# Retention's moments folded by TENSOR_REDUCE on VectorE with the square on ScalarE, and a new order where retention hands over to attention

### What is the reference?

```python
# x: (16, 512, 128)
x = x + layernorm(retention(layernorm(x)))       # q, k, v 128x128; scores * decay @ v
x = x + layernorm(transformer(layernorm(x)))     # 2 layers, 8 heads of 64, window 64

def retention(x, Wq, bq, Wk, bk, Wv):
    q = x @ Wq.T + bq ; k = x @ Wk.T + bk ; v = x @ Wv.T
    D = where(i >= j, 0.96875 ** (i - j), 0)
    return ((q @ k.T) * D) @ v

def layer(x, ...):
    q, k, v = split(shift_token(x) @ wqkv)       # then l2norm, scales, rotary
    x = x + local_attention(q, k, v) @ wo
    return x + gated_gelu_ffn(layernorm(shift_token(x)))
```

### Which lines change?

The fold's subtraction, its sums, the variance and the bias are written as TENSOR_REDUCE over interleaved columns of one tile `r_st` (and `r_nb`); the square of the difference becomes a ScalarE activation, and so does the copy of the first chunk state. The copy of the sums for GpSimd goes. In the last sequences the order on every engine changes: VectorE's part of tiles 1 and 2 comes one `ret` later, tile 2 and tile 3 are no longer split in two, GpSimd takes parts of them between parts of `ret(n)`, and the last sequence has its scores in bank 3 and its states in bank 4. The core of the diff:

```diff
+        def score_bank(r):
+
+            return 5 if r < SEQS - 1 else 3
+
+        def state_bank(r):
+
+            return 6 if r < SEQS - 1 else 4
+
+        def kinds(n):
+
+
+            return slice(0 if n < SEQS else TILES, TILES if n < 3 else 3 * TILES)
...
             for n in range(RET_LAST):
-                ret(n)
-                if n == SEQS - 1:
-                    step(Tile(0, 0, 1))
-                if SEQS < n <= SEQS + 3:
-                    step(Tile(0, 0, n - SEQS + 1))
+                if n == SEQS:
+                    sums(Tile(0, 0, 0))
+                    ret(n)
+                    scale(Tile(0, 0, 0))
+                    last_norm(n)
+                    add(n)
+                elif n == SEQS + 2:
+                    sums(Tile(0, 0, 1))
+                    add(n - 1)
+                    scale(Tile(0, 0, 1))
+                    normalise_p(Tile(0, 0, 0), 0)
+                    ret(n)
+                    normalise_p(Tile(0, 0, 0), 1)
+                    last_norm(n)
+                    sums(Tile(0, 0, 2))
+                    add(n)
+                    scale(Tile(0, 0, 2))
+                    normalise_p(Tile(0, 0, 1), 0)
+                    normalise_p(Tile(0, 0, 1), 1)
+                else:
+                    ret(n)
+                    if n > SEQS:
+                        last_norm(n)
+                if n == SEQS + 3:
+                    step(Tile(0, 0, 4))
...
+            def squared_diff(n):
+
+                j = kinds(n)
+                act.wait_ge(diff_ready, n + 1)
+                if n > 1:
+                    act.wait_ge(var_ready, n - 1)
+                nc.scalar.activation(r_st[:, n % 2, j, 4], r_diff[:, j], ACT.Square, scale=(DIM / 4.0) ** 0.5).then_inc(sq_ready, 1)
+
+            def first_state(r):
+
+                act.wait_ge(ret_w_done, r + 1)
+                if r:
+                    act.wait_ge(ret_o_done, r)
+                nc.scalar.activation(state[:, 0, :], ps[:, state_bank(r), 0:P], ACT.Copy).then_inc(state_first, 1)
...
                     nc.scalar.preload_act_table_set("natural_log_exp_and_others")
+                if n == SEQS:
                     exponents(Tile(0, 0, 1))
-                if n == SEQS:
+                if n == SEQS + 1:
+                    first_state(SEQS - 1)
                     squares(Tile(0, 0, 1))
-                if n == SEQS + 1:
                     evict(Tile(0, 0, 2))
+                if n == SEQS + 2:
                     exponents(Tile(0, 0, 2))
+                    squared_diff(n)
                     squares(Tile(0, 0, 2))
-                if n == SEQS + 2:
                     evict(Tile(0, 0, 3))
+                if n == SEQS + 3:
                     exponents(Tile(0, 0, 3))
-                if n == SEQS + 3:
+                    squared_diff(n)
                     step(Tile(0, 0, 4))
+                if n == SEQS + 4:
+                    squared_diff(n)
 
             for l in range(DEPTH):
                 tile_steps(act, l, BEGUN[l], 4, step)
...
-            def fold(n, a, b):
-
-
-                halves = stats[:, a:b, :, :].rearrange("p k t (h c) -> p (k t) c h", h=2)
-                k, t = slice(a * TILES, b * TILES), slice(a, b)
+            def fold(n):
+
+
+                halves = stats[:, :, :, :].rearrange("p k t (h c) -> p (k t) c h", h=2)
+                j, m = kinds(n), n % 2
                 dve.wait_ge(x_st, n + 1)
                 if n:
-                    dve.wait_ge(nb_step, n)
-                nc.vector.tensor_reduce(out=r_sum[:, k, :], in_=halves[:, :, 1:3, :], axis=AXX, op=ALU.add).then_inc(sum_ready, 1)
-                nc.vector.tensor_tensor(r_diff[:, t, :], stats[:, t, :, 1], stats[:, t, :, 4], ALU.subtract).then_inc(diff_ready, 1)
-                dve.wait_ge(diff_ready, n + 1)
-                nc.vector.scalar_tensor_tensor(out=r_diff[:, t, :], in0=r_diff[:, t, :], scalar=DIM / 4.0, in1=r_diff[:, t, :],
-                                               op0=ALU.mult, op1=ALU.mult).then_inc(sq_ready, 1)
+                    dve.wait_ge(sq_ready, n)
+                nc.vector.tensor_reduce(out=r_diff[:, j], in_=halves[:, j, 1, :], axis=AXX, op=ALU.subtract).then_inc(diff_ready, 1)
+                if n > 1:
+                    dve.wait_ge(scal_ready, n - 1)
+                nc.vector.tensor_reduce(out=r_st[:, m, j, 2:4], in_=halves[:, j, 1:3, :], axis=AXX, op=ALU.add).then_inc(sum_ready, 1)
+
+            def variance(n):
+
+                j, m = kinds(n), n % 2
                 dve.wait_ge(sum_ready, n + 1)
                 dve.wait_ge(sq_ready, n + 1)
-                if n > 1:
-                    dve.wait_ge(scal_ready, n - 1)
-                last = nc.vector.tensor_tensor(var[:, n % 2, t, :], r_sum[:, k, 1].rearrange("p (k t) -> p k t", t=TILES),
-                                               r_diff[:, t, :], ALU.add)
-                last.then_inc(var_ready, 1)
+                nc.vector.tensor_reduce(out=var[:, m, j], in_=r_st[:, m, j, 3:5], axis=AXX, op=ALU.add).then_inc(var_ready, 1)
...
-                    nc.vector.reciprocal(rstd[:, m, :, :], std[:, m, :, :]).then_inc(rstd_ready, 1)
+                    nc.vector.reciprocal(r_st[:, m, :, 1], std[:, m, :]).then_inc(rstd_ready, 1)
                     dve.wait_ge(rstd_ready, n + 1)
-                    nc.vector.scalar_tensor_tensor(out=nbias[:, m, :, :], in0=r_sum[:, :, 0].rearrange("p (k t) -> p k t", t=TILES),
-                                                   scalar=-0.5, in1=rstd[:, m, :, :], op0=ALU.mult, op1=ALU.mult).then_inc(nb_step, 1)
+                    nc.vector.tensor_reduce(out=r_nb[:, m, :, 0], in_=r_st[:, m, :, 0:3], axis=AXX, op=ALU.mult).then_inc(nb_step, 1)
                     dve.wait_ge(nb_step, n + 1)
-                    nc.vector.tensor_scalar(nbias[:, m, 0, :], nbias[:, m, 0, :], 1.0, None, ALU.add).then_inc(scal_ready, 1)
-                else:
-                    dve.wait_ge(sum_ready, n + 1)
-                    if n > ROOTS_FROM + 1:
-                        dve.wait_ge(scal_ready, n - 1)
-                    nc.vector.tensor_copy(r_sum2[:, n % 2, :], r_sum[:, TILES:3 * TILES, 0]).then_inc(nb_step, 1)
+                    nc.vector.tensor_reduce(out=nbias[:, m, :], in_=r_nb[:, m, :, :], axis=AXX, op=ALU.add).then_inc(scal_ready, 1)
                 if 0 <= n - 2 < SEQS:
                     r = n - 2
-                    dve.wait_ge(ret_w_done, r + 1)
-                    nc.vector.tensor_copy(state[:, 0, :], ps[:, 6, 0:P]).then_inc(state_step, 1)
                     for c in (1, 2):
-                        dve.wait_ge(state_step, 2 * r + c)
+                        if c == 1:
+                            dve.wait_ge(state_first, r + 1)
+                        else:
+                            dve.wait_ge(state_step, r + 1)
                         nc.vector.scalar_tensor_tensor(out=state[:, c, :], in0=state[:, c - 1, :], scalar=GAMMA ** float(P),
-                                                       in1=ps[:, 6, c * P:(c + 1) * P], op0=ALU.mult,
+                                                       in1=ps[:, state_bank(r), c * P:(c + 1) * P], op0=ALU.mult,
                                                        op1=ALU.add).then_inc(state_step if c == 1 else state_in, 1)
 
             def prepare():
                     rotation(0)
                 if n == SEQS - 3:
                     step(Tile(0, 0, 0))
...
                     rotation(0)
                 if n == SEQS - 3:
                     step(Tile(0, 0, 0))
-                if n == SEQS - 2:
+                if n == SEQS - 1:
                     step(Tile(0, 0, 1), rest=False)
-                if n == SEQS - 1:
+                if n == SEQS:
                     step(Tile(0, 0, 1), front=False)
-                if n == SEQS:
-                    step(Tile(0, 0, 2), rest=False)
                 if n == SEQS + 1:
-                    step(Tile(0, 0, 2), front=False)
-                    step(Tile(0, 0, 3), rest=False)
+                    step(Tile(0, 0, 2))
                 if n == SEQS + 2:
-                    step(Tile(0, 0, 3), front=False)
+                    step(Tile(0, 0, 3))
                 if n == SEQS + 3:
                     step(Tile(0, 0, 4))
 
...
+                    if t.at(2) and not t.layer:
+                        pe.wait_ge(decayed, SEQS)
+                        pe.wait_ge(state_in, SEQS)
...
-                        pe.wait_ge(decayed, SEQS)
-                        pe.wait_ge(state_in, SEQS)
-                        pe.wait_ge(rv_in, SEQS)
+                        pe.wait_ge(decayed, SEQS - 1)
+                        pe.wait_ge(state_in, SEQS - 1)
+                        pe.wait_ge(xnT_in, SEQS)
...
-                if n == SEQS:
-                    step(Tile(0, 0, 2), rest=False)
-                if n == SEQS + 1:
-                    step(Tile(0, 0, 2), front=False)
-                    step(Tile(0, 0, 3), rest=False)
-                if n == SEQS + 2:
```

(95 more changed lines are left out.)

### What did one profiled run look like?

How to read it: one execution, slowest core, us unless ns; L and a number is a source line. 1 busy time by engine, 2 the same in 40 slices (tenths; PEclk the granted TensorE clock), 3 DMA queues, 4 the chain that set the end, 5 groups by cost and what they waited for, 6 DMA issues and landing times.

```text
span 1474.3 us, 44618 instructions
## 1 busy us (share of the span) xinstructions
PE 1371.7 (93%) x14991; PEld 1111.4 (75%) x15023; DVE 1118.5 (76%) x3205; ACT 1213.1 (82%) x3898; POOL 1045.2 (71%) x978
## 2 busy tenths in 40 slices
PE   7986799999999999988998999999999999988996
PEld 6775577777777777766887677777777777777885
DVE  6985688888888888876445788888888888875664
ACT  4554699999999999985665999999999999975785
POOL 5765978877877888864222788788888887863675
PEclk9998899999999999998999999999999999997997
DMA  4100111111111111101000211111111111100011
GB/s 157 41 12 13 38 37 42 33 36 33 42 39 32 43 35 33 43 20 34 0 0 12 55 36 39 36 32 43 38 33 43 32 36 36 39 20 0 22 38 55
DMA packets 48071, 51.91 MB, mean 35 GB/s; under 512 B 6188, under 2 KB 32784, under 8 KB 48016
## 3 DMA queue, kind: packets, MB, share of 16 engines
q1 hardware_dynamic: 45280, 48.65, 13.5%
q10 hardware_dynamic: 2736, 2.58, 0.6%
HBM read 9.26 MB, written 4.19 MB: 9 GB/s over the span
## 4 chain that ended last, share of the span: by engine, by line
PE 58%; ACT 21%; DVE 9%; issue 8%; POOL 4%; ACTq 0%; DMA 0%; POOLq 0%; DVEq 0%
ACT prob L606 12%; PE ps L1432 9%; PE ps L1288 9%; PE ps L1322 8%; PE ps L1300 7%; PE ps L1463 5%; PE ps L1346 5%; PE ps L1395 4%; PE ps L1362 4%; ACT kT L646 3%; ACT sq L624 2%; ACT va L652 2%; PE ps L1314 2%; DVE stats L839 2%; PE ps L1382 2%
## 5 line engine op out<-in xcount | busy, mean ns | idle before, releaser
L606 ACT ACTIVATE prob<-ps,smax 128x128 f32<-128x128 f32 x1024 | 365.9, 391 | 3.7 <-DVE smax L1010 3.7
L1016 DVE TENSOR_TENSOR sT<-ps,tab 128x512 f32<-128x512 f32 x512 | 326.2, 679 | 51.6 <-ACT sq L624 38.5
L452 POOL TENSOR_TENSOR prob<-prob,rsum 128x512 f32<-128x512 f32 x256 | 266.6, 1042 | 111.1 <-DVE rsum L1002 111.1
L1288 PE MATMUL ps<-wqkv_hl,hT 128*128 128x512 f32 x1152 | 335.1, 418 | 6.7 <-ACT on_s L693 4.9
L441 POOL TENSOR_TENSOR qk_sum<-sT 128x1024 f32<-128x1024 f32 x128 | 302.4, 2362 | 51.2 <-DVE sT L1016 49.9
L446 POOL TENSOR_TENSOR qk_sum<-qk_sum,rn 128x512 f32<-128x512 f32 x256 | 262.1, 1045 | 63.6 <-DVE rn L1062 58.2
L606 ACT ACTIVATION_READ_ACCUMULATOR prob<-ps,smax 128x1 f32 x1024 | 237.1, 232 | 0.0
L1288 PEld LDWEIGHTS ps<-wqkv_hl,hT 128*128 128x128 f32 x1152 | 199.7, 191 | 37.6 <-ACT on_s L693 5.1
L1010 DVE TENSOR_REDUCE smax<-ps 128x4 f32<-128x512 f32 x256 | 174.9, 683 | 54.4 <-PE ps L1322 52.2
L615 ACT ACTIVATE pT<-ps 128x512 f32<-128x512 f32 x256 | 159.5, 623 | 46.3 <-PE ps L1300 46.3
L1300 PE MATMUL ps<-id_f,prob 128*128 128x128 f32 x1024 | 163.0, 282 | 1.4 <-POOL prob L452 0.9
(11 more groups left out here) (175 smaller groups left out, 2520.8 us busy)
## 6 DMA issues: line engine op xcount, KB each, us to landing
vb<-va SPq DMA_DIRECT2D x224, 128.0 KB, 2.3
xpair<-xf SPq DMA_DIRECT2D x64, 128.0 KB, 2.0
x<-in_x_dram SPq DMA_DIRECT2D x16, 256.0 KB, 2.7
out_dram<-x SPq DMA_DIRECT2D x16, 256.0 KB, 2.3
wqkv_s<-in_wqkv_dram SPq DMA_DIRECT2D x1, 768.0 KB, 4.7
wqkv_s<-in_wqkv_dram ACTq DMA_DIRECT2D x1, 768.0 KB, 4.1
w_s<-in_w_dram ACTq DMA_DIRECT2D x2, 341.0 KB
rot_s<-in_rot_dram SPq DMA_DIRECT2D x1, 512.0 KB, 6.0
```

The source lines that it names most:

```text
L452: nc.gpsimd.tensor_tensor(part, part, rsum[:, a * PAIRS:(a + 1) * PAIRS].unsqueeze(2).to_broadcast([P, PAIRS, P]), ALU.mult).then_inc(pn_r ...
L606: last = nc.scalar.activation(prob[:, j, :], ps[:, 3 + a, i * P:(i + 1) * P], ACT.Exp, bias=smax[:, j:j + 1], accum_out=psum_p[:, j:j + 1])
L1016: return nc.vector.tensor_tensor(dst[:, w, :].rearrange("p a (h d) -> p a h d", d=DH)[:, :, :, to:to + n], ps[:, w, :].rearrange("p a (h d ...
L1288: last = mm(ps[:, w, :], hT[:, x_part, c:c + P].bitcast(F32R), wqkv_hl[:, w_part, w * INNER:(w + 1) * INNER].bitcast(F32R), start=(x_part ...
```

### What were the times without the change?

| | before |
|---|---|
| median of three runs | 1476.4 us |
| profiled execution | 1476.12 us, span 1474.3 us |
| granted TensorE clock, mean | 0.974 of full speed |
| busy: PE, ACT, DVE, POOL | 1371.7, 1213.1, 1118.5, 1045.2 us |
| retention and the first attention tiles | about the first 181 us |
| L851 `r_diff` with 12 elements per partition, in the first 230 us | 13 times, 15.6 us in all, mean 1202 ns |
| L859 `var` with 12 elements per partition, in the first 230 us | 13 times, 2.2 us in all, mean 172 ns |

### What was expected?

VectorE was taken to set the pace in steady retention, with TensorE taking over after the change; at the handover no engine was full. 1476.4 - 9 (retention) - 10 (handover) = 1457 us, range 1447 to 1467 us.

### Did it help?

New time over old: 0.983, so faster.

The changed kernel takes 1451.0 us, the median of four runs (1447.6 to 1454.4), beside 1476.3 us before (four runs): a ratio of 0.983, with a 95% interval of 0.980 to 0.985. Its profiled execution took 1454.39 us, with a span of 1452.6 us. It is the slowest of the four, so the two traces lie 21.7 us apart where the medians lie 25.3 us apart.

The account below looks back on a forecast made before the run.

Parts of the forecast that it names:

- A two-input operation stands still, a reduce does not: Steady retention: VectorE's 12-element subtraction waits about 1.3 us per sequence beside GpSimd's addition; a one-input reduce should not wait.
- VectorE near 5.2 us a step: Steady retention: VectorE's time per sequence after the change, down from 6.52 us, with 0.4 us added for the ScalarE trip.
- TensorE takes over the pace: Steady retention after the change: TensorE sets the pace at 5.6 to 5.8 us, gaining some 0.8 us of 6.52 per sequence.
- Predicted for retention: 9 us: Gain over some ten steady sequences and the first, longer stalls, all counted as on the path.
- The handover, 10 us: Retention to attention: GpSimd's earlier sum of tile 1 and banks freed earlier gain 10 us, the less certain half.
- The way to a slower kernel: Last retention steps: VectorE waits for ScalarE's squares, clock stays low, handover costs 14 us more: 1481 us; slower given 0.04.

### Why was the prediction right, and where its sums were off?

The prediction was 1457 us, with 1447 to 1467 us as its range; the kernel takes 1451.0 us, 25.3 us less than before, where 19 us were forecast. **The main cause of the measured gain** is the new fold, and in it that VectorE no longer stands still beside GpSimd. In the kernel before, a 12-element subtraction with two inputs in SBUF took 1.47 us in every steady retention step and ended with GpSimd's 1.27 us addition. Written as a one-input reduce it takes 0.19 us, and the step goes from 6.52 to 5.31 us. VectorE's busy time goes from 6.22 to 4.58 us a step, and 1.28 of these 1.64 us are this one instruction. With the new fold and ScalarE's work alone, in the old order, the kernel took 1456.8 us, and with the new order and banks alone 1466.9 us, beside 1474.0 us for the kernel before in the same job. At GpSimd's sum for attention tile 5, where the first tiles are through, the fold alone is 14.9 us ahead of the kernel before, the order alone 9.3 us, and both together 23.2 us. "Handover" below means the stretch from VectorE's decay of the 13th sequence's scores to that sum.

- **A two-input operation stands still, a reduce does not: right, and shown from both sides.** With only the subtraction put back to two inputs the changed kernel took 1461.1 us, and the subtraction 1.35 us whenever the addition started beside it, in every second step; the step then took 5.76 us on average. That is 0.45 us of the 1.21 us that a step had gained; how the rest divides between the waits that stay away and the square and the copy that left VectorE was not tried. With only the subtraction made a reduce, the kernel before took 1471.1 us, 0.2% less and hardly clear of the spread: the wait moved to the two-input square, 1.23 us. So one operation alone is not enough. The change takes subtraction, square and variance out of the two-input form or off VectorE; whether two of them would do was not tried. The Trainium skill, "SBUF — State Buffer", section "Who interferes with whom", states this rule: VectorE and GpSimd share a pair of ports, an operation with two SBUF inputs contends with a GpSimd operation that reads SBUF, one with at most one SBUF input does not outside the two-port performance modes, and `tensor_reduce` never does on this chip. The 1.47, 1.23 and 0.19 us agree. The same section of the Trainium skill also says that whichever comes first blocks the other; here the subtraction was on record 0.06 us ahead of the addition (64.42 and 64.48 us) and was still the one to wait.
- **VectorE near 5.2 us a step: too high, and it didn't matter.** The prediction took the standing still, the product and the state copy off 6.52 us and added an estimated 0.4 us for the trip to ScalarE. VectorE is busy 4.58 us a step and waits 0.25 us for ScalarE's square. What pace it would keep without TensorE's limit no run shows.
- **TensorE takes over the pace: right; its pace was mis-sized.** The prediction put it at an estimated 5.6 to 5.8 us a step, and the gain at 0.8 us a step. It was 5.31 us and 1.2 us: in the changed kernel TensorE is busy 42.60 us of eight steps of 42.60 us, and the chain of waits never leaves it. The estimate had been taken down too little from the 6.07 us a step that the records of before show (36.39 us in six steps) for about as many matmuls a step, 42, at the same granted clock of 1.00. The starts of before would have given it: three groups of matmuls that wait for nothing start 0.90, 0.67 and 0.86 us after each other there (59.71, 60.61, 61.28, 62.14 us), and the same groups take 0.89, 0.67 and 0.86 us in the changed kernel. Predicted for retention: 9 us. Measured from the start to the decay of the 12th sequence's scores: 10.4 us. That these lie so close is partly luck: ten steady steps were counted at 0.8 us, while seven steps gained 1.2 us each (8.4 us), the four before them 2.5 us together, and the start lost 0.5 us.
- **The handover, 10 us: too small, and half its reason was beside the point.** It gave 12.8 us. Of these 4.4 us come with the new fold in the old order (87.4 to 83.0 us), a term that the prediction left out; 8.4 us come with the order and the banks on top of it. The prediction named two reasons: GpSimd sums the queries and keys of attention tile 1 early, and the banks of attention's transposes come free early. The banks are worth 1.1 us: with them put back the handover took 75.7 instead of 74.6 us. What it had missed is ScalarE's order. In the kernel before, the retention output `on_s` stood on ScalarE behind attention's exponentials and squares: it started at 135.97 us, though GpSimd had written the `nbias` that it needs by 128.36 us, and both GpSimd (7.38 us) and TensorE (2.60 us) waited for it. In the changed kernel it comes ahead of the exponentials, at 114.56 us, and neither waits for it there. With that one place put back the handover took 78.4 us, 3.7 us more, though GpSimd summed tile 1 as early as before. The last 3.6 us or so of the 8.4 lie in the orders of GpSimd, VectorE and TensorE together. They weren't tried one by one, so GpSimd's share stays open.
- **The way to a slower kernel**, squares in ScalarE's order that leave VectorE standing, a clock that stays low and a handover 14 us longer, did not come: VectorE waited 1.8 us for them in seven waits of the handover, 0.3 us at the longest. The handover's mean granted clock rose instead, from 0.84 to 0.92 of full speed in this stage, with TensorE busy 62.71 us of 87.42 before and 56.37 of 74.61 after. The rows of the handover, before, changed and with the fold alone (window, us, PE, PEld, DVE, ACT, POOL, clock, DMA):

```profile
95.14:182.56 87.42, 62.71 (x505) 50.06 (x504) 55.95 (x183) 48.52 (x148) 64.00 (x89) 0.84 0.10 25
```

```profile
84.78:159.39 74.61, 56.37 (x505) 45.34 (x505) 50.78 (x168) 49.09 (x157) 63.81 (x90) 0.92 0.11 29
```

```profile
84.67:167.65 82.98, 58.77 (x507) 47.20 (x506) 50.73 (x168) 50.55 (x158) 63.82 (x89) 0.90 0.10 26
```

GpSimd has the same 64 us of work in all three; what shrank is the waiting around it. What makes the fold's 4.4 us is not shown: VectorE is busy 5.2 us less, and TensorE, at the higher clock, 3.9 us less for about as many matmuls; the two weren't separated.

### What carries over to other kernels?

When an operation on a dozen elements takes over a microsecond, look at what the neighbour engine runs beside it, and whether both end together; then look at every two-input operation of that stretch, since here the removal of one alone passed the wait to the next. Where one stage hands over to another in fixed program order, look for the small result of the old stage that stands behind the new stage's work, here an output copy on ScalarE behind exponentials, and try it first. To find the next limit after such a gain, take the pace of the next engine from the starts of those of its instructions that wait for nothing (here 5.31 us a step) and not from its busy time (6.07 us).

### What did the runs show of the hardware?

- A two-input VectorE operation whose record starts 0.06 us (64.42 and 64.48) or 0.16 us (60.70 and 60.86) ahead of GpSimd's addition still ends with it, after 1.35 and 1.47 us, while the addition takes 1.27 us in both, as it does beside a reduce (1.26 us). One that started 0.57 us ahead took 0.22 us. Where between these the turn lies was not tried.
- With such a wait at the edge, steps can alternate: 4.93 and 6.58 us in turn, where the same kernel without the wait has 5.31 us in each. Why they alternate was not tested.
- The unchanged part of the kernel, some 1290 us, took 1288.5 to 1293.6 us in eight traces, with a mean granted clock over the whole execution of 0.973 to 0.980; the timed runs of the changed kernel differ by 6.8 us, from 1447.6 to 1454.4 us.
